# A fused attention, feed-forward and routed-expert kernel: rows scattered with at most two transfers under way, a product tile between one and the next

## The chip, the cores and the metric

The kernel runs on one core of one Trainium2 chip. The metric is the device time of one execution in microseconds (us): 1329.07 us, the median of 3 runs from 1328.17 to 1332.26.

## What is computed

Eight sequences of 1024 rows with 256 features. Each row is normalized (xn) and two branches are added to x: a transformer block (sliding-window attention with 16 heads, then a feed-forward part with 1024 hidden units) and a layer of eight experts of which each row goes through the one with the highest score.

```python
def _L0_attn_ref(x, Wq, ...):
    a = sliding_window_attn(x, Wq, bq, Wk, bk, Wv, bv, Wo, bo)
    h = layer_norm(a + x, g1, b1)
    f = gelu(h @ W1 + c1) @ W2 + c2
    return layer_norm(f + h, g2, b2)

def _L0_ffn_ref(x, gate_w, expert_w):
    scores = einsum('bsh,eh->bse', x, gate_w)
    onehot = one_hot(argmax(scores, -1), 8)
    return x + einsum('bsef,bse->bsf', einsum('bsh,efh->bsef', x, expert_w), onehot)

xn = layernorm(x)
out = x + _L0_attn_ref(xn, ...) + _L0_ffn_ref(xn, ...)
```

## The kernel before

The instruction streams of all five engines are written out by hand, with semaphores between them. The unit of work is a turn, one sequence b of the eight (S = 1024 rows as T = 8 tiles of 128, D = 256). Within a turn the work of b is interleaved with that of b + 1:

- 32 steps of attention (exponentials on ScalarE, selects L500 and L505 on GpSimd, values on TensorE), beside which xn of b + 1 and its queries and keys are made;
- `b_stage`: the output projection and the first normalization of b; its result n1 lies in pool2, which the profile calls `pool`;
- `d_stage`: the feed-forward part of b. First 16 hidden units (`w1_unit`: matmuls L1172, L1173, L1175; gelu on ScalarE L1109; a high part on ScalarE L1068 and a low part on VectorE L855). Between them stand score matmuls of b + 1 (L1265, L1281) whose maxima VectorE takes (L763), and the routing of b + 1: `ranks` on TensorE, `routing_tiles`, `routing_positions` and `routing_experts` on VectorE, which give each row its place `pos` among the rows sorted by expert. Then 8 tiles of the second matmul (L1477, L1478, L1481), each with one or two of the 15 tiles of sorted rows of b + 1: transposes (`sorted_transposes`, L1240), high part (L1032), low part (`xs_low`, L754), expert matmuls, and the store of the result.

The rows of b + 1 are sorted through HBM. `send` on GpSimd issues eight indirect DMAs (L538), each writing the 128 rows of a tile of xn, 1 KB a row, to their places in xs_dram. All eight add to one semaphore, `scat`; `load_sorted` on SyncE waits for its full count (L332) and then loads three tiles at a time (L338). `fetch` (L551) gathers the experts' results of b in the same way, with an addition.

`residual_mlp` on GpSimd prepares the residual of the feed-forward part in place: n1 times g1 for eight tiles (L527, one product tile each, after TensorE's four transposes of n1), then plus c2 + b1 (L530). Each adds one to h_rdy. VectorE waits for all 16 ahead of the first `xs_low` of `d_stage` (L882), since the sum f + h is made there tile by tile (L830).

The order on GpSimd in a turn is: 32 steps of selects (with two accumulating DMAs of b + 1 between them), `fetch(b)`, two `rstd_half`, `residual_attn(b + 1)`, `send(b + 1)`, `residual_mlp(b)`, eight `rstd`. `send(0)` stands in the prologue. The last turn has no `send`, so that there are seven in turns. On SyncE `load_sorted(b + 1, 0)` follows `fill_bo(b + 1)`; behind it stand the second load, the stores of the experts' results and the load of x for b + 2.

Of the kernel before, what the change touches and what calls it, by code (L numbers as in the profile page):

```python
# [54 lines left out]
def build(nc, x, Wq, bq_c, Wk, bk_c, Wv, bv, Wo, bo, g1_c, b1, W1, c1_c, W2, c2, g2, b2, gateT, expT, b1_c, g1_row, out):  # L55
# [4 lines left out]
    T = S // P  # L60
# [3 lines left out]
    TH = T // 2  # L64
# [40 lines left out]
    with ExitStack() as ctx:  # L105
        def sb(name, shape, dt):
            return ctx.enter_context(nc.sbuf_tensor(name, shape, dt))

        def count(name, per, credit=0):
            return Count(ctx.enter_context(nc.semaphore(name)), per, credit)  # L110
# [15 lines left out]
        bc = sb("bc", [P, 6, D], F32)  # L126
# [8 lines left out]
        xn = sb("xn", [P, T, D], F32)  # L135
# [36 lines left out]
        n1 = pool2[:, 0:T * D].rearrange("p (t d) -> p t d", t=T)  # L172
# [42 lines left out]
        onehot = count("onehot", 6)  # L215
        kept = count("kept", 1)
        rank_ps, route = count("rank_ps", 1), count("route", 12)
        scat = count("scat", 16 * T)

        xs_in = [count(f"xs_in{i}", 16 * ((NT // RUN + 1 - i) // 2)) for i in range(2)]  # L220
        y_st = [count(f"y_st{i}", 16 * ((NT + 1 - i) // 2)) for i in range(2)]
# [18 lines left out]
        nT_ps, nT_h, nT_l = count("nT_ps", 4), count("nT_h", 4), count("nT_l", 4)  # L240
        u_ps, gel, g_hi, g_lo = (count(n, 2 * FC) for n in ("u_ps", "gel", "g_hi", "g_lo"))
        h_rdy = count("h_rdy", 2 * T)
# [3 lines left out]
        passed = ctx.enter_context(nc.semaphore("passed"))  # L246
# [16 lines left out]
        def _(sp):  # L263
# [64 lines left out]

            def load_sorted(b, g):
                if g == 0:  # L330
                    sp.wait_ge(scat.sem, scat.at(b, 16 * T))
                    sp.sem_inc(passed, 1)  # L332
                    sp.wait_ge(xnbo_in.sem, xnbo_in.at(b, 16))
                    sp.sem_inc(passed, 1)
                    sp.wait_ge(res_x.sem, res_x.at(b, 16))
                if g >= 2:
                    sp.wait_ge(xs_ps.sem, xs_ps.at(b, RUN * (g - 1)))
                sp.dma_start(xs[:, g % 2 * RUN:g % 2 * RUN + RUN, :],  # L338
                             xs_dram[g * RUN * P:(g + 1) * RUN * P, :].rearrange("(t p) d -> p t d", p=P)).then_inc(xs_in[g % 2].sem, 16)

            def sorted_tiles(b, x_next=True):
                load_sorted(b, 0)
                load_sorted(b, 1)
                for i in range(NT):
                    if i % RUN == RUN - 1 and i // RUN + 2 < NT // RUN:
                        load_sorted(b, i // RUN + 2)
                    sp.wait_ge(y_ev.sem, y_ev.at(b, i + 1))
                    sp.dma_start(ys_dram[i * P:i * P + P, :], ys[:, i % 2, :]).then_inc(y_st[i % 2].sem, 16)
                    if i == 3:
                        max_rows_out(b, 0)  # L350
                    if i == 5:
                        max_rows_in(b, 0)
                    if i == 2 and x_next:
                        load_x(b + 1)
# [67 lines left out]
        def _(pool):  # L422
# [8 lines left out]
            def rstd(b, i, veps, rsd, t=None):  # L431

                if t is None:
                    pool.wait_ge(veps.sem, veps.at(b, 1))
                    nc.gpsimd.tensor_tensor(rs[:, i, :], ve[:, i, :], neghalf[:, :], ALU.pow).then_inc(rsd.sem, 1)
                else:
                    pool.wait_ge(veps.sem, veps.at(b, t + 1))
                    nc.gpsimd.tensor_tensor(rs[:, i, t:t + 1], ve[:, i, t:t + 1], neghalf[:, 0:1],  # L438
                                            ALU.pow).then_inc(rsd.sem, 1)

            def rstd_half(b, hf):

                s = slice(hf * TH, hf * TH + TH)
                pool.wait_ge(ve1.sem, ve1.at(b, hf + 1))
                nc.gpsimd.tensor_tensor(rs[:, 1, s], ve[:, 1, s], neghalf[:, 0:TH], ALU.pow).then_inc(rs1.sem, 1)
# [49 lines left out]
            def band(b, k):  # L495

                pool.wait_ge(ex_done.sem, ex_done.at(b, 2 * k + 2))
                pool.sem_inc(passed, 1)
                p = prob[:, (k + 2) % 3, :, 0:2 * W]
                nc.gpsimd.affine_select(out=p, in_=p, compare_op=ALU.is_ge, fill=0.0, base=0,  # L500
                                        pattern=[[0, 4], [1, 2 * W]], channel_multiplier=-1).then_inc(masked.sem, 1)
                if k in SHARED:
                    return
                p = prob[:, (k + 2) % 3, :, 2 * W:QW]
                nc.gpsimd.affine_select(out=p, in_=p, compare_op=ALU.is_ge, fill=0.0, base=0,  # L505
                                        pattern=[[0, 4], [-1, 2 * W]], channel_multiplier=1).then_inc(masked.sem, 1)

            def residual_xn(b):
                pool.wait_ge(res_cp.sem, res_cp.at(b, 16))
                pool.sem_inc(passed, 1)  # L510
                pool.wait_ge(xn_rdy.sem, xn_rdy.at(b, T))
                nc.gpsimd.dma_start(res_dram[b], xn[:, :, :], accum_op=ALU.add).then_inc(res_x.sem, 16)

            def residual_b2(b):
                pool.wait_ge(res_x.sem, res_x.at(b, 16))
                nc.gpsimd.dma_start(res_dram[b], bc[:, 3:4, :].broadcast_to([P, T, D]), accum_op=ALU.add).then_inc(res_st.sem, 16)

            def residual_attn(b):
                pool.wait_ge(bo_in.sem, bo_in.at(b, 16))
                nc.gpsimd.dma_start(xnbo[:, :, :], xn[:, :, :], accum_op=ALU.add).then_inc(xnbo_in.sem, 16)  # L520

            def residual_mlp(b):

                pool.wait_ge(nT_ps.sem, nT_ps.at(b, 4))
                pool.sem_inc(passed, 1)
                for t in range(T):
                    nc.gpsimd.tensor_tensor(n1[:, t, :], n1[:, t, :], bc[:, 4, :], ALU.mult).then_inc(h_rdy.sem, 1)  # L527
                pool.wait_ge(h_rdy.sem, h_rdy.at(b, T))
                for t in range(T):
                    nc.gpsimd.tensor_tensor(n1[:, t, :], n1[:, t, :], bc[:, 5, :], ALU.add).then_inc(h_rdy.sem, 1)  # L530

            def send(b):

                for t in range(T):
                    if t == 0:
                        pool.wait_ge(route.sem, route.at(b, ROUTE_POS))
                        pool.sem_inc(passed, 1)
                    nc.gpsimd.indirect_dma_start(out=xs_dram[:, :], out_offset=bass.IndirectOffsetOnAxis(ap=pos[:, t:t + 1], axis=0),  # L538
                                                 in_=xn[:, t, :], in_offset=None).then_inc(scat.sem, 16)

            def fetch(b, last):

                pool.wait_ge(kept.sem, kept.at(b, 1))
                pool.sem_inc(passed, 1)
                for sent in y_st:
                    pool.wait_ge(sent.sem, sent.at(b + 1, 0))
                    pool.sem_inc(passed, 1)
                pool.wait_ge(res_in.sem, res_in.at(b, 16))
                pool.sem_inc(passed, 1)
                for t in range(T):  # L550
                    nc.gpsimd.indirect_dma_start(out=res_r[:, t, :], out_offset=None, in_=ys_dram[:, :],  # L551
                                                 in_offset=bass.IndirectOffsetOnAxis(ap=pos_y[:, t:t + 1], axis=0),
                                                 compute_op=ALU.add).then_inc(y_in.sem, 16)

            def turn(b, last):
                for k in range(STEPS):
                    band(b, k)
                    if k == XN_AT - 2 and not last:
                        rstd(b + 1, 0, ve0, rs0)
                    if k == RES_AT and not last:  # L560
                        residual_xn(b + 1)
                    if k == RES_AT + T and not last:
                        residual_b2(b + 1)
                fetch(b, last)
                for hf in range(2):
                    rstd_half(b, hf)
                if not last:
                    residual_attn(b + 1)
                    send(b + 1)
                residual_mlp(b)  # L570
                for t in range(T):
                    rstd(b, 2, ve2, rs2, t)

# [2 lines left out]
            residual_b2(0)  # L576
            residual_attn(0)
            pool.wait_ge(xs_fill.sem, 16)
            send(0)
            pool.wait_ge(prep.sem, N_PREP_D)  # L580
            for b in range(NB - 1):
                turn(b, False)
            turn(NB - 1, True)


# [1035 lines left out]
```

## Time and profile before

| | |
|---|---|
| median of 3 runs | 1329.07 us |
| the profiled execution | 1330.01 us, its span 1328.2 us |
| TensorE busy | 1144.3 us (86%) |
| VectorE, ScalarE, GpSimd busy | 896.7, 728.4, 674.6 us |
| software DMA queue (GpSimd's) | 41.95 MB, 17.2% of 16 engines |
| hardware DMA queue (SyncE's) | 132.43 MB, 34.7% |

The profile is of one execution. Its times are microseconds from the span's start. A group's busy time says how long its instructions ran, a wait says how long an engine stood and what ended it; "remote" and "another core or an unknown queue" are what the profile writes where it finds no instruction that ended just before the semaphore changed. The chain follows the last instruction back, at each step to what released it. PEclk is the granted clock of TensorE as a share of full speed. DMA instructions of GpSimd are shown with the time for writing their descriptors, not that of the transfer.

### The profile page before, as it was taken

The page shows a single profiled execution, that of the slowest core. Times are in us where ns is not written, and L with a number is a line of the kernel's source. Part 1 is how long each engine was busy: PE and PEld are TensorE (multiplying, and loading weights), DVE is VectorE, ACT ScalarE, POOL GpSimd, SP SyncE. Part 2 cuts the span into 40 slices and gives each one's busy share as a digit, 9 for nine tenths or more (in the row PEclk, how much of TensorE's full clock was granted, in tenths as well). Part 3 has the DMA queues.
Part 4 walks back from the last instruction along what each step waited for, and adds up shares of the span by engine and source line. Part 5 has one row for each costly group of instructions (what it writes and reads, how often), then busy time and mean ns, then how long its engine had stood idle before and what let it go on. Part 6 is the DMA issues. An engine that isn't in the chain of part 4 may idle for free.

```text
span 1328.2 us, 32163 instructions
## 1 busy us (share of the span) xinstructions
PE 1144.3 (86%) x11726; PEld 676.5 (51%) x11726; DVE 896.7 (68%) x2105; ACT 728.4 (55%) x1498; POOL 674.6 (51%) x856
## 2 busy tenths in 40 slices
PE   0636898899989999899988999899998999799887
PEld 0323436474546536384455646375364745375346
DVE  8564667676677756686576856677676766776455
ACT  1222675438563575537663485637764386635771
POOL 5410474608743475517744376515745177424861
PEclk9956999999999999999999999899999999999989
DMA  8594279134953369234873259433882349522010
GB/s 275 128 229 143 99 153 198 62 123 130 220 132 108 118 142 205 84 121 130 196 150 108 89 133 223 116 112 114 162 189 77 108 131 239 135 64 99 11 24 33
DMA packets 126230, 176.43 MB, mean 133 GB/s; under 512 B 11104, under 2 KB 95968, under 8 KB 122976
## 3 DMA queue, kind: packets, MB, share of 16 engines
q1 hardware_dynamic: 103168, 132.43, 34.7%
q0 software_dynamic: 22912, 41.95, 17.2%
q8 instruction: 100, 1.64, 0.5%
q14 instruction: 50, 0.41, 0.1%
HBM read 82.85 MB, written 85.07 MB: 126 GB/s over the span
## 4 chain that ended last, share of the span: by engine, by line
PE 61%; DVE 12%; ACT 11%; issue 8%; POOL 5%; another core or an unknown queue 2%; DMA 1%; POOLq 0%; DVEq 0%; ACTq 0%
PE bank L1387 8%; PE bank L1273 7%; PE bank L1172 5%; PE bank L1175 5%; PE bank L1173 5%; PE bank L1265 4%; PE bank L1481 4%; DVE m_sb L763 3%; PE bank L1477 3%; PE bank L1478 3%; PE bank L1204 2%; ACT pool L995 2%; ACT pool L1054 2%; PE bank L1240 2%; ACT bank L1109 2%
## 5 line engine op out<-in xcount | busy, mean ns | idle before, releaser
L1054 ACT ACTIVATE pool<-bank 128x512 f32<-128x512 f32 x512 | 278.9, 599 | 91.8 <-PE bank L1273 89.4
L763 DVE TENSOR_REDUCE m_sb<-bank 128x2 f32<-128x384 f32 x512 | 259.5, 551 | 90.3 <-PE bank L1281 70.8
L500 POOL TENSOR_SCALAR_AFFINE_SELECT pool<-pool 128x512 f32<-128x512 f32 x256 | 190.7, 746 | 129.9 <-ACT pool L1054 88.6
L438 POOL TENSOR_TENSOR rs<-ve,neghalf 128x1 f32<-128x1 f32 x64 | 36.7, 574 | 302.8 <-DVE ve L840 250.8
L1387 PE MATMUL bank<-pool,v_a 128*32 128x256 f32 (+2 forms) x2560 | 156.5, 336 | 12.7 <-POOL pool L505 9.3
L1265 PE MATMUL bank<-k_s,q_s 48*64 48x192 f16 x2048 | 95.6, 261 | 82.4 <-DVE m_sb L763 71.6
L1040 ACT ACTIVATE xn<-bank 128x256 f32<-128x256 f32 x120 | 46.0, 383 | 189.9 <-PE bank L1175 178.2
L1273 PE MATMUL bank<-q_s,k_s 128*128 128x256 f16 (+1 forms) x1024 | 138.5, 275 | 11.0 <-ACT pool L1054 6.3
L855 DVE TENSOR_TENSOR pool<-bank,pool 128x512 f16<-128x512 f32 x128 | 88.1, 688 | 65.6 <-ACT pool L1068 53.9
L505 POOL TENSOR_SCALAR_AFFINE_SELECT pool<-pool 128x512 f32<-128x512 f32 x200 | 130.2, 651 | 0.0
L1109 ACT ACTIVATE bank<-bank,c1c 128x512 f32<-128x512 f32 x128 | 84.7, 662 | 76.2 <-PE bank L1175 38.6
L1265 PEld LDWEIGHTS bank<-k_s,q_s 48*64 48x64 f16 x2048 | 40.3, 107 | 152.5 <-issue 151.3
L1478 PE MATMUL bank<-w_l,pool 128*128 128x256 f16 x512 | 115.6, 273 | 0.0
L1477 PE MATMUL bank<-w_h,pool 128*128 128x256 f16 x512 | 115.6, 273 | 0.0
L551 POOL DMA_INDIRECT res_r<-ys_dram,pos_y x64 | 99.7, 1557 | 18.4 <-issue 18.4
L1273 PEld LDWEIGHTS bank<-q_s,k_s 128*128 128x128 f16 (+1 forms) x1024 | 53.7, 96 | 107.7 <-issue 98.3
L1387 PEld LDWEIGHTS bank<-pool,v_a 128*32 128x32 f32 x2560 | 53.3, 108 | 89.9 <-issue 47.5
L538 POOL DMA_INDIRECT xs_dram<-xn,pos x64 | 63.1, 985 | 66.8 <-DVE own L742 49.4
L1172 PE MATMUL bank<-tr_h,w_h 128*128 128x512 f16 x240 | 94.5, 394 | 0.0
L1173 PE MATMUL bank<-tr_l,w_h 128*128 128x512 f16 x240 | 93.7, 390 | 0.0
L775 DVE TENSOR_TENSOR pool<-pool,keep 128x512 f32<-128x512 f32 x56 | 39.3, 703 | 80.1 <-ACT pool L1054 80.1
L1068 ACT ACTIVATE pool<-bank 128x512 f16<-128x512 f32 x128 | 76.6, 598 | 3.8
(174 smaller groups left out, 2444.5 us busy)
## 6 DMA issues: line engine op xcount, KB each, us to landing
pair_dram<-pool SPq DMA_DIRECT2D x96, 256.0 KB
xn<-xs_dram SPq DMA_DIRECT2D x40, 384.0 KB, 3.8
ys_dram<-xn SPq DMA_DIRECT2D x120, 128.0 KB, 1.8
q_s<-pair_dram SPq DMA_DIRECT2D x32, 384.0 KB
k_s<-pair_dram SPq DMA_DIRECT2D x32, 384.0 KB
x_sb<-in_L_attn_x SPq DMA_DIRECT2D x8, 1024.0 KB, 7.5
res_dram<-in_L_attn_x SPq DMA_DIRECT2D x8, 1024.0 KB, 7.1
res_dram<-xn POOLq DMA_DIRECT2D x8, 1024.0 KB, 7.8
```

What stands on the lines that cost most here:

```text
L500: nc.gpsimd.affine_select(out=p, in_=p, compare_op=ALU.is_ge, fill=0.0, base=0, pattern=[[0, 4], [1, 2 * W]], channel_multiplier=-1).then_ ...
L505: nc.gpsimd.affine_select(out=p, in_=p, compare_op=ALU.is_ge, fill=0.0, base=0, pattern=[[0, 4], [-1, 2 * W]], channel_multiplier=1).then_ ...
L763: nc.vector.tensor_reduce(m_sb[:, 4 * g + par:4 * g + 4:2, t], max_bank(j, par)[:, 0:2 * WIN].rearrange("p (h c) -> p h c", h=2), AX.X, AL ...
L1054: nc.scalar.activation(prob[:, (k + 2) % 3, par::2, :], score_bank(k, par)[:, :].rearrange("p (h q) -> p h q", h=2), ACT.Exp, scale=EXP_SC ...
L1109: nc.scalar.activation(UB[u % 5][:, :], UB[u % 5][:, :], ACT.Gelu_apprx_tanh, bias=c1c[:, c:c + 1], scale=1.0 / WS).then_inc(gel.sem, 1)
L1172: nc.tensor.matmul(dst, lh[c], rh[c], start=start and c == 0, stop=False)
L1173: nc.tensor.matmul(dst, lh[c], rl[c], start=False, stop=False)
L1265: return nc.tensor.matmul(out[W * n:W * n + W, i * WIN:i * WIN + WIN], q_s[r, 2 * h + par, q:q + W], k_s[r, h, q - W:q + 2 * W], start=i = ...
L1273: return nc.tensor.matmul(out[:, i * QW:i * QW + QW], k_s[r, h, W + t * P:W + t * P + P], q_s[r, 2 * h + par, t * P:t * P + QW], start=Tru ...
L1387: mm = nc.tensor.matmul(OB[hf][32 * hl:32 * hl + 32, a - hf * HALF:z - hf * HALF], v_a[:, t, 4 * g + hl, :], prob[:, (k + 2) % 3, hl, q0:q ...
L1477: nc.tensor.matmul(dst, gH[hf][:, f, s], w2_h[:, f], start=f == 0, stop=False)
L1478: nc.tensor.matmul(dst, gH[hf][:, f, s], w2_l[:, f], start=False, stop=False)
```

## The change

`send(b + 1)` in a turn no longer issues its eight scatters in a row. Behind each scatter t comes the product of tile t of sequence b, taken out of `residual_mlp(b)`. From the third scatter on GpSimd first waits until the scatter two before it has landed. For that the semaphore `scat` is split in two, for even and odd tiles, and SyncE waits for both ahead of its load. The eight additions stay in `residual_mlp`. The prologue's `send(0, first=True)` has neither waits nor products, and in the last turn, which has no `send`, `residual_mlp(b, last)` makes the products itself.

```diff
-        scat = count("scat", 16 * T)
+        scat = [count(f"scat{i}", 16 * TH) for i in range(2)]
 
         xs_in = [count(f"xs_in{i}", 16 * ((NT // RUN + 1 - i) // 2)) for i in range(2)]
         y_st = [count(f"y_st{i}", 16 * ((NT + 1 - i) // 2)) for i in range(2)]
@@ -328,8 +328,9 @@
 
             def load_sorted(b, g):
                 if g == 0:
-                    sp.wait_ge(scat.sem, scat.at(b, 16 * T))
-                    sp.sem_inc(passed, 1)
+                    for sent in scat:
+                        sp.wait_ge(sent.sem, sent.at(b, 16 * TH))
+                        sp.sem_inc(passed, 1)
                     sp.wait_ge(xnbo_in.sem, xnbo_in.at(b, 16))
                     sp.sem_inc(passed, 1)
                     sp.wait_ge(res_x.sem, res_x.at(b, 16))
@@ -519,24 +520,34 @@
                 pool.wait_ge(bo_in.sem, bo_in.at(b, 16))
                 nc.gpsimd.dma_start(xnbo[:, :, :], xn[:, :, :], accum_op=ALU.add).then_inc(xnbo_in.sem, 16)
 
-            def residual_mlp(b):
-
-                pool.wait_ge(nT_ps.sem, nT_ps.at(b, 4))
-                pool.sem_inc(passed, 1)
-                for t in range(T):
-                    nc.gpsimd.tensor_tensor(n1[:, t, :], n1[:, t, :], bc[:, 4, :], ALU.mult).then_inc(h_rdy.sem, 1)
+            def product(b, t):
+                if t == 0:
+                    pool.wait_ge(nT_ps.sem, nT_ps.at(b, 4))
+                    pool.sem_inc(passed, 1)
+                nc.gpsimd.tensor_tensor(n1[:, t, :], n1[:, t, :], bc[:, 4, :], ALU.mult).then_inc(h_rdy.sem, 1)
+
+            def residual_mlp(b, last):
+
+                if last:
+                    for t in range(T):
+                        product(b, t)
                 pool.wait_ge(h_rdy.sem, h_rdy.at(b, T))
                 for t in range(T):
                     nc.gpsimd.tensor_tensor(n1[:, t, :], n1[:, t, :], bc[:, 5, :], ALU.add).then_inc(h_rdy.sem, 1)
 
-            def send(b):
+            def send(b, first=False):
 
                 for t in range(T):
                     if t == 0:
                         pool.wait_ge(route.sem, route.at(b, ROUTE_POS))
                         pool.sem_inc(passed, 1)
+                    if t >= 2 and not first:
+                        pool.wait_ge(scat[t % 2].sem, scat[t % 2].at(b, 16 * (t // 2)))
+                        pool.sem_inc(passed, 1)
                     nc.gpsimd.indirect_dma_start(out=xs_dram[:, :], out_offset=bass.IndirectOffsetOnAxis(ap=pos[:, t:t + 1], axis=0),
-                                                 in_=xn[:, t, :], in_offset=None).then_inc(scat.sem, 16)
+                                                 in_=xn[:, t, :], in_offset=None).then_inc(scat[t % 2].sem, 16)
+                    if not first:
+                        product(b - 1, t)
 
             def fetch(b, last):
 
@@ -567,7 +578,7 @@
                 if not last:
                     residual_attn(b + 1)
                     send(b + 1)
-                residual_mlp(b)
+                residual_mlp(b, last)
                 for t in range(T):
                     rstd(b, 2, ve2, rs2, t)
 
@@ -576,7 +587,7 @@
             residual_b2(0)
             residual_attn(0)
             pool.wait_ge(xs_fill.sem, 16)
-            send(0)
+            send(0, first=True)
             pool.wait_ge(prep.sem, N_PREP_D)
             for b in range(NB - 1):
                 turn(b, False)
```

## Rows read from the trace of the kernel before

**Rows 1.** The page: busy time, share of the span, instructions of each engine.

```profile
PE 1144.3 (86%) x11726; PEld 676.5 (51%) x11726; DVE 896.7 (68%) x2105; ACT 728.4 (55%) x1498; POOL 674.6 (51%) x856
```

**Rows 2.** The page: the chain that ended last, shares of the span.

```profile
PE 61%; DVE 12%; ACT 11%; issue 8%; POOL 5%; another core or an unknown queue 2%; DMA 1%; POOLq 0%; DVEq 0%; ACTq 0%
```

**Rows 3.** The same chain in order of time: start, length (us), what; three of seven.

```profile
241.12 2.27 another core or an unknown queue
...
1001.49 4.84 another core or an unknown queue
...
1153.90 4.44 another core or an unknown queue
```

**Rows 4.** Waits, whole run: who waited for whom, us in total, times, longest.

```profile
ACT bank L1109 <- remote: 32.0, 7, 4.9
...
DVE m_sb L763 <- remote: 18.6, 9, 3.3
```

**Rows 5.** Timeline, GpSimd, one turn: start, length, engine, line, operation, tiles, [idle before].

```profile
689.64 1.07 POOL L538 DMA_INDIRECT xs_dram<-xn,pos  x1 [6.45 <-DVE own L742]
...
698.67 0.97 POOL L538 DMA_INDIRECT xs_dram<-xn,pos  x1 [0.30 <-issue]
699.67 5.50 POOL L527 TENSOR_TENSOR pool<-pool,bc 128x256 f32<-128x256 f32 x8
...
705.24 5.52 POOL L530 TENSOR_TENSOR pool<-pool,bc 128x256 f32<-128x256 f32 x8
```

**Rows 6.** Timeline of the same turn, the other engines.

```profile
694.82 0.36 PE L1265 MATMUL bank<-k_s,q_s 48*64 48x192 f16 x8
...
696.10 0.59 PE L1175 MATMUL bank<-tr_h,w_l 128*128 128x512 f16 x2
...
697.40 0.59 PE L1175 MATMUL bank<-tr_h,w_l 128*128 128x512 f16 x2
...
699.73 1.02 DVE L763 TENSOR_REDUCE m_sb<-bank 128x2 f32<-128x384 f32 x2 [2.38 <-remote]
...
700.90 0.36 PE L1265 MATMUL bank<-k_s,q_s 48*64 48x192 f16 x8 [2.91 <-DVE m_sb L763]
...
701.10 0.66 ACT L1109 ACTIVATE bank<-bank,c1c 128x512 f32<-128x512 f32 x1 [4.47 <-remote]
701.25 0.92 SPq L338 DMA_DIRECT2D xn<-xs_dram  x2
...
705.59 0.40 PE L1265 MATMUL bank<-k_s,q_s 48*64 48x192 f16 x8
...
708.79 0.36 PE L1265 MATMUL bank<-k_s,q_s 48*64 48x192 f16 x8
...
711.93 0.36 PE L1265 MATMUL bank<-k_s,q_s 48*64 48x192 f16 x8 [1.27 <-DVE m_sb L763]
...
712.33 0.44 PE L1240 MATMUL bank<-ident,xn 128*128 128x128 f32 x2
...
713.56 0.41 DVE L754 TENSOR_TENSOR pool<-bank,pool 128x256 f16<-128x256 f32 x1
```

**Rows 7.** Windows: stretch, length, busy us (instructions) by engine, PEclk, DMA share, GB/s.

```profile
690.00:696.00 6.00, 5.53 (x46) 2.38 (x45) 4.49 (x9) 4.43 (x7) 4.61 (x5) 1.00 0.25 90
696.00:702.00 6.00, 3.09 (x26) 1.29 (x24) 1.72 (x3) 1.47 (x4) 5.24 (x7) 1.00 0.24 87
702.00:708.00 6.00, 6.00 (x32) 2.25 (x31) 3.89 (x7) 4.41 (x8) 5.92 (x10) 0.72 0.39 131
355.00:360.00 5.00, 5.00 (x44) 4.59 (x42) 2.24 (x7) 1.91 (x8) 4.09 (x4) 1.00 1.13 313
```

**Rows 8.** Timeline, GpSimd: the first and the fourth gather of a turn.

```profile
351.82 1.67 POOL L551 DMA_INDIRECT res_r<-ys_dram,pos_y  x1 [0.17 <-issue]
...
357.49 1.53 POOL L551 DMA_INDIRECT res_r<-ys_dram,pos_y  x1 [0.30 <-issue]
```

**Rows 9.** SyncE's two loads of sorted rows (L338) of this turn.

```profile
DMA to landing us min/median/max: 3.0/3.3/3.7
```

## The prediction

> **What bounds the kernel now.** I first read the busy shares: TensorE is at 86% of the span [rows 1], so time must be looked for where it stands still. The chain that ended last is 61% TensorE, and 2% of it, some 26 us, is "another core or an unknown queue" [rows 2]. There is only one core, so this deserves a look. In order of time the chain shows one such piece of 2.3 to 4.8 us in each of seven turns, 152 us apart, where the feed-forward's first matmuls run [rows 3]. The wait table names its two sides: ScalarE's gelu (L1109) stood 32.0 us in 7 waits and VectorE's maxima (L763) 18.6 us in 9, released by nobody the profile can name [rows 4]. The longest is 4.9, the mean of ScalarE's 4.6: it is the same wait every turn.
>
> The timeline of one turn shows what is late. GpSimd's eight scatters start at 689.64 and 698.67, the first and the last [rows 5]. TensorE's score matmuls of 694.82 and the hidden units whose last matmuls start at 696.10 and 697.40 are over by about 698, yet VectorE's reduction of those scores starts at 699.73 and the gelu of the finished unit at 701.10 [rows 6]. TensorE's work is done and its consumers are told 3 to 4 us late. VectorE goes on 0.09 us after the last scatter's instruction ends (698.67 + 0.97 = 699.64); ScalarE goes on 0.15 us before SyncE, which waits for the landing of all scatters, issues its load at 701.25 [rows 5, 6]. So the release coincides with the end of the scatter train, and the trouble begins only around its fifth scatter: the six microseconds before 696 have TensorE busy 5.53 of 6.00, the six after it 3.09 [rows 7]. Then TensorE, having waited 2.91 us, runs at a lower granted clock: 0.72 over 702 to 708, a mix of its levels 2.4 and 1.2 GHz [rows 6, 7]. This is a time coincidence repeated seven times; what inside the chip holds the signals back, no row tells.
>
> What it costs is read from the score steps. Undisturbed ones are 3.20 and 3.14 us apart (705.59, 708.79, 711.93), so 3.17; the two disturbed ones take 6.08 and 4.69 (694.82, 700.90, 705.59) [rows 6]. Excess: 10.77 - 6.34 = **4.43 us a turn**, 31.0 us over seven.
>
> **The change, part by part.**
> *Spacing.* In seven turns a product (L527) stands behind each scatter. Eight products take 5.50 us, 0.69 each [rows 5]. Scatters now follow each other at (698.67 - 689.64)/7 = 1.29 us, of which 0.97 is the instruction and 0.30 a gap. With the product between, the step is at least 0.97 + 0.69 = 1.66 (the gap hides behind the product) and at most 1.96 (it stays). I take a gap of 0.17, which a GpSimd indirect DMA behind a select had [rows 8]: 0.03 + 0.97 + 0.69 + 0.17 = 1.86. So the last scatter starts 7 x (1.86 - 1.29) = 4.0 us later against the first (2.6 to 4.7).
>
> *The added waits.* Scatter t waits for the landing of t - 2. From the last scatter's start to SyncE's load are 2.58 us [rows 5, 6], which bounds issue to landing from above. Two steps of 1.66 or more are 3.3 us, so six waits a turn end before the instruction is due: cost nothing. What the semaphore instructions themselves take is less than 0.05 each, since the gather of 351.82 stands behind four waits and started 0.17 after the select [rows 8]; the product that runs meanwhile covers it, and without that cover it would be 6 x 0.05 = 0.3 a turn. Even today 2.58/1.29 = 2 transfers are under way, so **the limit itself binds nothing; only the spacing is new**.
> The Trainium skill (DMA: Bandwidth & Descriptors, "Anatomy of one DMA — SWDGE (gpsimd) path") gives a fixed cost of about 2.0 us and bytes/436e3, an estimate of 2.3 us for 128 KB, most of it the write receipt from the target memory. By it, too, the waits are free and a limit of two changes nothing in how much is under way, which speaks against this change: a queue that is too long cannot be what it mends. The trace agrees (2.58 at most); what the time would be if nothing but the limit counted is the third rival below.
>
> *Products earlier.* Their own wait, for the transposes of n1, is over by then: the positions that the scatters wait for come behind VectorE's low part of hidden unit 2, which TensorE computes after the last of these transposes. The eight additions (L530) follow the last product. GpSimd's work is the same sum; the additions end after 7 x 1.86 + 0.97 + 0.69 + 5.5 = 20.2 us from the first scatter, where it is 705.24 + 5.52 - 689.64 = 21.1 now [rows 5]. VectorE waits for them ahead of its first low part of the sorted rows (L754, at 713.56, 23.9 from the first scatter [rows 6]). With 4.4 us saved it would want that at 19.5 and gets it at 20.2. Behind that wait stand the low part and the first residual sum; the low part is needed only by the expert matmuls behind a whole W2 tile, some 2.9 us after L1240. Cost nothing; if that cover is gone, 0.7.
>
> *SyncE.* Two waits for one are register-sized. But its load of sorted rows moves with the last scatter: issued 11.6 us after the first scatter, landed 3.0 later, 14.6 [rows 6, 9], now 14.6 + 4.0 = 18.6. TensorE wants it at L1240, 712.33 - 689.64 = 22.69 after the first scatter [rows 6]: a cover of 8.1 us today. If 4.43 us of stall go, TensorE is there at 18.26, and waits 0.35 us. So **the cover is just used up**. With the step at 1.66 no wait is left; at 1.96 it is 14.6 + 4.7 - 18.26 = 1.0.
>
> *Where the stall goes.* This is the part that no row of before shows: scatters 1.86 us apart. The nearest rows are (a) the first four scatters of each train, which leave TensorE 5.53 of 6.00 busy [rows 7], and (b) the eight gathers (L551), which move the same rows, start every 1.89 us ((357.49 - 351.82)/3 [rows 8]) and leave TensorE busy 5.00 of 5.00 at a DMA share above 1 [rows 7]. The ends are a saving of all 4.43 and a loss of 4.0 (rival two). I take all of it, because the spacing then equals that of (b), the nearer row.
>
> The sum: 4.43 - 0.35 = 4.08 a turn, x 7 = 28.6 us. The prologue's scatters are untouched. What follows in the turn is a chain of matmuls, set by its own work and by no fixed moment, so the gain passes on. The profiled execution took 1330.01 us (span 1328.2 and 1.8 around it), 0.94 over the median. 1330.01 - 28.6 - 0.94 = 1300.5; I say **1300.5**. Within this case the ends are 31.0 saved (1298) and, with a wait of 1.0 us for the sorted rows and behind it again the clock's price of 4.69 - 3.17 = 1.5, (4.43 - 2.5) x 7 = 13.5 saved (1315).
>
> **The rivals.**
> 1. *The stall is only shortened.* TensorE's signals are held behind each scatter and let go in the product's pause. For it: two consumers are released at different moments, 1.4 us apart, so some do get through. Against it: the first four scatters hold nothing. A step loses one pause and keeps the clock: half of 4.43 saved, 15.5 us, 1314.
> 2. *The train's end decides* (the other side). The hold begins in the train and ends only when the last scatter has landed, as it does in all seven turns. The train grows by 4.0 us, TensorE stands through it: 4.0 x 7 = 28 us more, 1357. It decides from the point where the fifth scatter still starts the hold at an unchanged moment; if the hold begins as much later as the fifth scatter does (4 x 0.57 = 2.3), 1.7 a turn is left, 1341. Against it: row (b).
> 3. *It does not do what it says.* The limit binds nothing; if the hold belongs to something else in that stretch (or to a number of scatters, whatever their distance), it keeps its length and place. TensorE then reaches L1240 at 22.7 with the rows there at 18.6: 1329, give or take 2.
>
> **How the numbers follow.** The forecast's case has 0.50, the first rival 0.18, the second 0.17, the third 0.12, and 0.03 stays for an unforeseen loss. The likeliest case's own range is 1298 to 1315. The range for 8 in 10 reaches over it, rival one and rival three: 1297 to 1332; what it leaves out is rival two. A measurement of this kernel tells about 0.3% (4 us) from no change. Faster by more: 0.50 + 0.18 = 0.68. Within it: 0.12 and 0.01 of the unforeseen, 0.13. Slower: 0.17 and the other 0.02, 0.19.
>
> **What would show it.** Right: no waits of L1109 and L763 without a named releaser in the seven turns; score steps of 3.2 throughout; no granted clock below 1 there; scatters 1.7 to 2.0 apart with products between; SyncE's load of sorted rows 15.6 after the first scatter; a short wait, 0 to 1 us, of L1240 for it; the "unknown" share of the chain near the prologue's alone. Wrong: unnamed waits that end with the last scatter, now near 15.5 us after the first (rival two); unnamed waits of one to two microseconds spread over the train (rival one); the same 4.5 us (rival three); or L1240 waiting over 1 us and the clock falling behind it.

## The result and the profile after

The changed kernel took 1322.40 us, the median of 18 runs (1314.27 to 1330.69), and the kernel before, run beside it, 1333.49 (1328.17 to 1339.18). The ratio is 0.9922 with a 95% interval of 0.9902 to 0.9942: some 11 us less, where 28.6 were forecast. The forecast of 1300.5 also started from a kernel before at 1329.07, which is 4.4 us below its median here. The profiled executions say much the same: 1317.31 (span 1315.5) against 1330.01, 12.7 less. The profiled 1317.31 is one of the shortest of its kernel, 5 us under the median.

The page of the changed kernel, busy time and the chain that ended last (engines only); they answer to [rows 1, 2]:

```profile
PE 1143.2 (87%) x11726; PEld 678.2 (52%) x11726; DVE 896.9 (68%) x2105; ACT 729.7 (55%) x1498; POOL 678.8 (52%) x856
...
PE 56%; DVE 12%; POOL 10%; issue 8%; ACT 7%; DMA 5%; SPq 0%; another core or an unknown queue 0%; POOLq 0%; DVEq 0%; ACTq 0%
```

The unnamed share has gone from 2% to 0%, DMA's from 1% to 5% and GpSimd's from 5% to 10%: the chain now runs through the scatters, the products between them and the load behind them. Where engines stand for these, the wait table of the seven turns (225 to 1170 us) tells: who waited for whom, us in total, times, longest. It answers to [rows 4].

```profile
DVE pool L765 <- POOL pool L536: 13.2, 7, 2.7
...
PE bank L1251 <- DMA xn<-xs_dram: 10.5, 7, 2.5
...
POOL xs_dram L547 <- DMA xs_dram<-xn,pos: 3.3, 3, 1.4
```

No wait in this stretch is left without a named releaser. In its place TensorE's first transposes of the sorted rows (L1251, L1240 before) wait for SyncE's load in all seven turns, 1.5 us on average, and three scatters wait for a landing. GpSimd's timeline of the turn that [rows 5] show:

```profile
680.65 1.07 POOL L547 DMA_INDIRECT xs_dram<-xn,pos  x1 [6.45 <-DVE own L753]
681.75 0.74 POOL L527 TENSOR_TENSOR pool<-pool,bc 128x256 f32<-128x256 f32 x1
...
687.48 1.00 POOL L547 DMA_INDIRECT xs_dram<-xn,pos  x1 [1.12 <-DMA xs_dram<-xn,pos]
...
689.41 0.98 POOL L547 DMA_INDIRECT xs_dram<-xn,pos  x1 [0.17 <-issue]
...
695.15 1.00 POOL L547 DMA_INDIRECT xs_dram<-xn,pos  x1 [0.17 <-issue]
...
697.00 5.49 POOL L536 TENSOR_TENSOR pool<-pool,bc 128x256 f32<-128x256 f32 x8
```

Here the first, fourth, fifth and eighth scatter are shown. The gap ahead of a scatter that waits for nothing is the 0.17 that was taken. The product between two scatters takes 0.74, not 0.69, so a step is 1.93 (687.48 to 689.41), not 1.86. The fourth scatter waited 1.12 us for the landing of the second, which had been issued 4.8 us before. The last one starts 14.50 after the first here; it is 13.5 in the four turns without such a wait, 14.1 and 14.8 in the other two with one. And the other engines' timeline of the same turn, beside [rows 6]:

```profile
697.75 0.91 SPq L339 DMA_DIRECT2D xn<-xs_dram  x2
...
698.43 0.36 PE L1276 MATMUL bank<-k_s,q_s 48*64 48x192 f16 x8 [1.23 <-DVE m_sb L774]
...
700.95 0.66 PE L1251 MATMUL bank<-ident,xn 128*128 128x128 f32 x2 [2.05 <-DMA xn<-xs_dram]
...
702.63 0.42 DVE L765 TENSOR_TENSOR pool<-bank,pool 128x256 f16<-128x256 f32 x1 [2.45 <-POOL pool L536]
...
706.09 0.36 PE L1276 MATMUL bank<-k_s,q_s 48*64 48x192 f16 x8
```

SyncE's load goes out 2.60 us after the last scatter, and TensorE starts on its rows 3.20 later, having stood 2.05 us. Behind that the next scores start 5.14 us after the transposes (706.09 - 700.95), where they took 3.64 in the kernel before (712.33 in [rows 6] to 715.97). The windows of the changed kernel show why (stretch, length, busy us of PE, PEld, DVE, ACT, POOL, then PEclk, DMA share, GB/s), first in the scatter train, then behind the load:

```profile
686.60:692.60 6.00, 5.96 (x49) 2.53 (x47) 4.33 (x9) 4.74 (x9) 4.72 (x6) 1.00 0.12 44
...
700.00:703.00 3.00, 2.05 (x10) 1.58 (x11) 0.55 (x2) 0.38 (x1) 2.48 (x4) 0.61 0.45 155
```

At about the place in the turn where TensorE was busy 3.09 of six microseconds before [rows 7] it is busy 5.96 of 6.00: the hold (TensorE's matmuls done, their consumers told late) is gone. But having stood 1.23 and then 2.05 us it runs on at a granted clock of 0.61 over these three microseconds, a mix of 1.2 and 2.4 GHz.

The whole account over seven turns, from the start of each first scatter. The transposes start after 159.0 us in sum before (22.38 to 23.94) and after 138.2 now (19.22 to 20.71): 20.8 less. From there to the next scores it takes 35.2 in sum against 25.5: 9.7 of it are given back. That leaves 11.1, and the spans differ by 12.7; the other 1.6 us I have not located.

### The profile page after: what moved, and what is told of

Its sections match the earlier page's. It is cut to its first block, busy times and chain, and to the rows that moved or that the text cites. A ratio compares the mean times of both kernels' runs of the same rounds, so it can differ in the third digit from the quotient of the medians.

```text
span 1315.5 us, 32213 instructions
## 1 busy us (share of the span) xinstructions
PE 1143.2 (87%) x11726; PEld 678.2 (52%) x11726; DVE 896.9 (68%) x2105; ACT 729.7 (55%) x1498; POOL 678.8 (52%) x856
## 3 DMA queue, kind: packets, MB, share of 16 engines
q8 instruction: 100, 1.64, 0.5%
## 4 chain that ended last, share of the span: by engine, by line
PE 56%; DVE 12%; POOL 10%; issue 8%; ACT 7%; DMA 5%; SPq 0%; another core or an unknown queue 0%; POOLq 0%; DVEq 0%; ACTq 0%
PE bank L1398 8%; PE bank L1284 7%; PE bank L1492 4%; PE bank L1183 4%; PE bank L1489 3%; PE bank L1488 3%; PE bank L1184 3%; PE bank L1186 3%; PE bank L1276 3%; POOL pool L527 3%; POOL xs_dram L547 2%; PE bank L1215 2%; DVE m_sb L774 2%; ACT pool L1065 2%; ACT pool L1006 2%
## 5 line engine op out<-in xcount | busy, mean ns | idle before, releaser
L1398 PE MATMUL bank<-pool,v_a 128*32 128x256 f32 (+2 forms) x2560 | 155.7, 335 | 13.2 <-POOL pool L506 9.9
L1489 PE MATMUL bank<-w_l,pool 128*128 128x256 f16 x512 | 122.1, 282 | 0.0
L1488 PE MATMUL bank<-w_h,pool 128*128 128x256 f16 x512 | 121.7, 281 | 0.0
```

What stands on the lines that cost most here:

```text
L1398: mm = nc.tensor.matmul(OB[hf][32 * hl:32 * hl + 32, a - hf * HALF:z - hf * HALF], v_a[:, t, 4 * g + hl, :], prob[:, (k + 2) % 3, hl, q0:q ...
L1488: nc.tensor.matmul(dst, gH[hf][:, f, s], w2_h[:, f], start=f == 0, stop=False)
L1489: nc.tensor.matmul(dst, gH[hf][:, f, s], w2_l[:, f], start=False, stop=False)
```

## Experiments

The theory: spacing alone ends the hold, and what went missing was spent on the sorted rows' late load. The rivals were that the limit of two ends it, or that the hold was only shortened or replaced. The times are medians, the ratios those to the kernel before, run beside them on the same chip. Experiments one to four shared one chip (kernel before 1331.89), five, six, seven and nine a second (1342.26), ten to thirteen a third (1339.27).

**One: the changed kernel without its waits.**

```diff
-                    if t >= 2 and not first:
-                        pool.wait_ge(scat[t % 2].sem, scat[t % 2].at(b, 16 * (t // 2)))
-                        pool.sem_inc(passed, 1)
```

> The changed kernel without the waits between scatters: products still stand behind each scatter, the limit of two under way is gone. Theory spacing (the distance of about 1.93 us alone removes the hold of TensorE's signals): no unnamed waits of the gelu and the maxima, the last scatter 13.5 us after the first in all seven turns (the three landing waits, 3.3 us in all, gone), so 1 to 4 us less than the changed kernel, ratio to the kernel before 0.989 to 0.992. Rival limit (the waits do it): the unnamed waits return, at 3 to 4.5 us a turn, and the time is 1330 to 1360, ratio 1.00 or above.

1314.60 us, ratio 0.9867 (0.9844 to 0.9891). That is better than the 0.989 to 0.992 that was expected. No unnamed wait in the turns, the first step 2.02 and all others 1.91 to 1.94, the last scatter at +13.5 in all seven turns. So the spacing ends the hold alone, and the limit isn't needed for it. The load is still late:

```profile
PE bank L1248 <- DMA xn<-xs_dram: 9.1, 7, 2.2
```

Six of the waits are 1.07 to 1.30 us, one 2.24, where the load itself landed late.

**Two: the limit without the spacing**, all eight products behind the last scatter. Here and in three, four and six only this table differs (scatter: products behind it):

```diff
+BEHIND = {7: [0, 1, 2, 3, 4, 5, 6, 7]}
...
                     if not first:
-                        product(b - 1, t)
+                        for i in BEHIND.get(t, ()):
+                            product(b - 1, i)
```

> The limit alone: the scatters wait for the landing of the one two before, and all eight products follow the last scatter as in the kernel before. Theory spacing: two steps of 1.29 us are 2.58, a landing takes up to 2.58, so the waits hardly stretch the train (step 1.3 to 1.4 us) and the hold stays: unnamed waits of 3 to 4.5 us a turn, ratio 0.995 to 1.01. Rival limit: the unnamed waits go, the train is 9 to 10.5 us long, the sorted rows land ahead of TensorE, and the time falls by all of the stall, 31 us, ratio 0.977.

1332.48 us, ratio 0.9997 (0.9975 to 1.0020): no change. But neither for the reason that my third rival gave nor as expected: both theories put down ahead of this run are wrong. Its GpSimd timeline, one turn:

```profile
694.53 1.07 POOL L548 DMA_INDIRECT xs_dram<-xn,pos  x1 [6.43 <-DVE own L755]
695.91 0.99 POOL L548 DMA_INDIRECT xs_dram<-xn,pos  x1 [0.30 <-issue]
697.84 0.97 POOL L548 DMA_INDIRECT xs_dram<-xn,pos  x1 [0.93 <-DMA xs_dram<-xn,pos]
699.99 0.98 POOL L548 DMA_INDIRECT xs_dram<-xn,pos  x1 [1.18 <-issue]
701.27 0.97 POOL L548 DMA_INDIRECT xs_dram<-xn,pos  x1 [0.30 <-issue]
703.19 0.97 POOL L548 DMA_INDIRECT xs_dram<-xn,pos  x1 [0.95 <-DMA xs_dram<-xn,pos]
704.47 0.97 POOL L548 DMA_INDIRECT xs_dram<-xn,pos  x1 [0.30 <-issue]
706.38 0.97 POOL L548 DMA_INDIRECT xs_dram<-xn,pos  x1 [0.94 <-DMA xs_dram<-xn,pos]
707.37 5.51 POOL L528 TENSOR_TENSOR pool<-pool,bc 128x256 f32<-128x256 f32 x8
712.97 5.50 POOL L537 TENSOR_TENSOR pool<-pool,bc 128x256 f32<-128x256 f32 x8
```

The limit does bind here. A scatter that waits starts 3.2 us after the one two before it (703.19 - 699.99), not 2.58, so every second step becomes 1.9. Over the seven turns:

```profile
DVE pool L767 <- POOL pool L537: 33.9, 7, 5.8
POOL xs_dram L548 <- DMA xs_dram<-xn,pos: 28.2, 25, 2.5
```

The hold is gone here too: TensorE is busy 5.97 of the six microseconds from 700.5, no wait in the turns is unnamed, and the transposes start 29.4 us earlier in sum. But products and additions now come behind a train that takes 11.0 to 13.1 us, and VectorE's wait for the additions (L767) stands 4.8 us a turn. From the transposes to the next scores it takes 53.6 us in sum instead of 25.5, which gives 28.1 of the 29.4 back. A new wait has taken the old one's place, and the median is what it was. (The profiled execution is one of the long ones, 1342.01.)

**Three: the first four scatters close**, then a product behind the fourth to seventh, four behind the last; no waits.

```diff
+BEHIND = {3: [0], 4: [1], 5: [2], 6: [3], 7: [4, 5, 6, 7]}
```

> No waits, four scatters back to back, then one product behind each of the fourth to the seventh, the last four products behind the eighth. The last scatter starts 3 x 1.29 + 4 x 1.93 = 11.6 us after the first, 1.9 less than in the changed kernel. Theory rate (the hold grows only while scatters stay 1.29 apart beyond the fourth): no unnamed waits, the sorted rows land at 17.3, ahead of TensorE's 18.25, no wait and no fall of the granted clock there: all of 31 us, about 1300, ratio 0.975 to 0.980. Rival backlog (four close ones already leave a backlog that later ones at 1.93 do not let drain): unnamed waits of 1 to 4 us a turn, ratio 0.985 to 1.00.

1302.54 us, ratio 0.9784 (0.9759 to 0.9809), the best of this chip. One turn of it:

```profile
674.44 1.07 POOL L545 DMA_INDIRECT xs_dram<-xn,pos  x1 [6.45 <-DVE own L752]
...
678.40 0.98 POOL L545 DMA_INDIRECT xs_dram<-xn,pos  x1 [0.30 <-issue]
...
680.31 1.00 POOL L545 DMA_INDIRECT xs_dram<-xn,pos  x1 [0.17 <-issue]
...
686.07 0.98 POOL L545 DMA_INDIRECT xs_dram<-xn,pos  x1 [0.17 <-issue]
...
688.65 0.91 SPq L340 DMA_DIRECT2D xn<-xs_dram  x2
...
692.21 0.36 PE L1275 MATMUL bank<-k_s,q_s 48*64 48x192 f16 x8 [1.23 <-DVE m_sb L773]
692.61 0.44 PE L1250 MATMUL bank<-ident,xn 128*128 128x128 f32 x2
```

The last scatter starts at +11.6, the load goes out at +14.2, and TensorE's transposes start 18.17 us after the first scatter with no wait for rows, at full clock (1.00 in the windows behind it): that is the forecast's 18.26. The wait of 1.23 us for the maxima stands there as it did before (1.27 [rows 6]); by itself it costs no clock.

**Four: scatters in close pairs**, two products behind each pair; no waits.

```diff
+BEHIND = {1: [0, 1], 3: [2, 3], 5: [4, 5], 7: [6, 7]}
```

> No waits, scatters in pairs 1.29 apart, two products between pairs: the same mean rate as the changed kernel, with 2.6 us between pairs; the last scatter starts about 12.9 us after the first, 0.6 earlier. Theory rate: no unnamed waits; the sorted rows land near 18.6, a wait of about 0.4 us, ratio 0.980 to 0.988. Rival distance (each scatter must stand alone): part of the unnamed waits returns, 1 us or more a turn, ratio above 0.990.

1308.16 us, ratio 0.9816 (0.9786 to 0.9846). No hold. The last scatter starts at +13.04 and TensorE waits a mere 0.40 to 0.63 us ahead of the transposes. Two turns of it, then the windows behind those transposes:

```profile
699.79 0.41 PE L1250 MATMUL bank<-ident,xn 128*128 128x128 f32 x2 [0.40 <-DVE pool L865]
703.66 0.36 PE L1275 MATMUL bank<-k_s,q_s 48*64 48x192 f16 x8
```

```profile
850.25 0.41 PE L1250 MATMUL bank<-ident,xn 128*128 128x128 f32 x2 [0.59 <-DMA xn<-xs_dram]
855.53 0.36 PE L1275 MATMUL bank<-k_s,q_s 48*64 48x192 f16 x8
```

```profile
699.80:703.80 4.00, 3.93 (x40) 3.13 (x44) 2.16 (x5) 0.38 (x1) 2.38 (x4) 1.00 0.15 46
850.25:854.25 4.00, 4.00 (x22) 2.89 (x23) 1.12 (x3) 0.38 (x1) 2.19 (x4) 0.58 0.11 38
```

With 0.40 (which the profile puts down to VectorE) the granted clock stays 1.00 and the next scores start 3.87 us later; with 0.59 it is 0.58 and they start 5.28 later. Six of the seven turns of this profile, all with 0.54 or more, show 5.28. So a wait of half a microsecond for the rows, behind the one of 1.2 for the maxima, came with 1.64 us more in clock. The profiled execution is the longest of six (1314.16, the others from 1302.30); how many turns of the others pay that price is not on record. In experiments three, four and one the medians grow with the place of the last scatter: +11.6, +13.04, +13.54, and 1302.5, 1308.2, 1314.6 us.

**Six: six close scatters**, one product behind the sixth and the seventh, the rest behind the last; no waits.

```diff
+BEHIND = {5: [0], 6: [1], 7: [2, 3, 4, 5, 6, 7]}
```

> No waits, six scatters back to back, then one product behind the sixth and one behind the seventh, the other six behind the eighth. The last starts 5 x 1.29 + 2 x 1.93 = 10.3 us after the first. Theory count (the hold needs about five close ones, as in the kernel before, where it begins 5.7 us after the first): unnamed waits return, shorter than before since two pauses let signals out, 1 to 3 us a turn, ratio 0.985 to 0.995. Rival whole train (the hold needs all eight close ones): none, ratio 0.975 to 0.980, like experiment three.

1324.52 us, ratio 0.9859 (0.9828 to 0.9890), 23 us over experiment five on the same chip, and its transposes start 23.0 us later in sum than five's. The hold is back in part (waits of the whole run; 3.3 us of VectorE's are the prologue's train of eight, which this experiment leaves as it is):

```profile
ACT bank L1119 <- remote: 14.9, 8, 3.1
...
DVE m_sb L773 <- remote: 9.6, 8, 3.3
```

One turn of it:

```profile
690.15 0.96 POOL L545 DMA_INDIRECT xs_dram<-xn,pos  x1 [0.30 <-issue]
...
692.05 0.99 POOL L545 DMA_INDIRECT xs_dram<-xn,pos  x1 [0.17 <-issue]
...
693.18 0.56 DVE L773 TENSOR_REDUCE m_sb<-bank 128x2 f32<-128x384 f32 x1 [0.32 <-remote]
693.86 0.66 ACT L1119 ACTIVATE bank<-bank,c1c 128x512 f32<-128x512 f32 x1 [1.72 <-remote]
693.97 0.98 POOL L545 DMA_INDIRECT xs_dram<-xn,pos  x1 [0.17 <-issue]
```

VectorE and ScalarE go on before the eighth scatter is even issued, in all seven turns, here 3.0 and 3.7 us after the start of the sixth (690.15), the last close one. So the hold does not wait for the end of the train. When exactly it ends is open: in the kernel before ScalarE goes on 2.4 us after the start of the last close scatter (701.10 - 698.67 [rows 5, 6]) and here 3.7 after it, so the landing of the last close one does not set the moment alone, and the seventh scatter, one product behind, may have prolonged it.

**Seven: the kernel before with plain transfers** in place of the indirect scatters, with the same bytes and from the same engine. What this kernel leaves out is the sorting: the rows go to HBM in their old order, so that the experts' results are wrong. It is for timing alone.

```diff
-                    nc.gpsimd.indirect_dma_start(out=xs_dram[:, :], out_offset=bass.IndirectOffsetOnAxis(ap=pos[:, t:t + 1], axis=0),
-                                                 in_=xn[:, t, :], in_offset=None).then_inc(scat.sem, 16)
+                    nc.gpsimd.dma_start(xs_dram[t * P:t * P + P, :], xn[:, t, :]).then_inc(scat.sem, 16)
```

> The kernel before with its eight scatters replaced by eight plain DMAs of GpSimd that write each tile of xn to consecutive rows (left out: the sorting of the rows, so the experts' branch works on unsorted rows). Same bytes, same queue, same place. Theory queue (any train of GpSimd's DMAs to HBM holds TensorE's signals): unnamed waits of gelu and maxima as before, 3 to 5 us a turn, time as before. Rival indirect (it is the address list or the row descriptors of the scatter): no unnamed waits, time lower by about 31 us, ratio 0.975 to 0.985.

1297.23 us, ratio 0.9653 (0.9611 to 0.9696):

```profile
669.79 1.68 POOL L538 DMA_DIRECT2D xs_dram<-xn  x3 [6.19 <-DVE pos L737]
671.92 2.68 POOL L538 DMA_DIRECT2D xs_dram<-xn  x5 [0.46 <-issue]
...
688.21 0.44 PE L1239 MATMUL bank<-ident,xn 128*128 128x128 f32 x2
```

Eight transfers 0.53 us apart, closer than ever, and nothing is held: the transposes start at +18.42 in every turn. Each lands 2.0 to 3.3 us after its issue, so some four are under way at once, twice as many as with the scatters. So neither these bytes nor the number under way make the hold. That it takes indirect transfers is likely but not fully shown: this train is over after 3.8 us, when a train of scatters has reached its fourth and holds nothing either. A plain train as long as that of the scatters was not run.

**Five, nine, ten to thirteen: is VectorE's wait for the additions covered?** In five (on three), nine (on two) and ten (on the changed kernel) the wait is moved behind the low part that it stands ahead of; eleven and twelve are the changed kernel and three once more, thirteen is five once more.

```diff
-                dve.wait_ge(h_rdy.sem, h_rdy.at(b, 2 * T))
-                dve.sem_inc(passed, 1)
                 for t in range(T):
                     for i in tiles_at(t):
                         if not last:
                             xs_low(b + 1, i)
+                    if t == 0:
+                        dve.wait_ge(h_rdy.sem, h_rdy.at(b, 2 * T))
+                        dve.sem_inc(passed, 1)
```

> Experiment three (products from the fourth scatter on, no waits) with VectorE's wait for the eight additions moved from ahead of the first low part of the sorted rows to behind it. In experiment three VectorE still stood 10.3 us in seven such waits, 1.6 at most. Theory covered (my prediction's step: the low part is needed only behind a whole W2 tile): no change, ratio 0.976 to 0.981. Rival exposed (the wait delays the first residual sum or the expert matmuls): 3 to 8 us less, ratio 0.971 to 0.975.

1301.53 us, ratio 0.9687 (0.9659 to 0.9715), beside a kernel before that was 10 us slower here than on the first chip. Against three's 1302.54 that tells nothing apart, which is why thirteen and twelve were run together.

> Experiment two (the limit alone, all products behind the last scatter) with VectorE's wait for the additions moved behind the first low part. In experiment two the unnamed waits were gone, yet the time was that of before, and VectorE stood 33.9 us in seven waits for the additions. Theory place taken (that wait took the stall's place through the low part): most of the gain appears, 10 to 25 us, ratio 0.981 to 0.993; the residual sum still waits. Rival (the loss lies elsewhere, in the scatters' own waits): ratio 0.997 to 1.003.

1323.72 us, ratio 0.9850 (0.9816 to 0.9884), against 1332.48 for two (0.9997, on the other chip): the place of the wait was part of the price there. The rest stays, as VectorE's first residual sum, the next that needs the additions, now waits 29.2 us in 7 times for them.

> The changed kernel with VectorE's wait for the additions moved behind the first low part of the sorted rows. In the changed kernel VectorE stood 13.2 us in seven such waits, 2.7 at most. Prediction's step (covered by the W2 tile behind L1240's place): the same time as the changed kernel beside it, within 0.3%. Rival exposed: up to 13 us less, 1%.

1323.02 us, ratio 0.9873 (0.9852 to 0.9893).

> The changed kernel itself, for a comparison on one chip. Both theories: 1315 to 1325, since the wait for the sorted rows (1.0 to 2.5 us a turn) and the granted clock behind it hold it back, whatever the chip does to the kernel before.

1321.96 us, ratio 0.9866 (0.9846 to 0.9887). Ten and eleven differ by 1.1 us: in the changed kernel VectorE's wait (16.0 us in 7 here) costs nothing that these runs can tell.

> Experiment three again, beside the changed kernel. Theory cover (the missing gain of the changed kernel is the wait for the sorted rows, 10.5 us in the profile, the clock behind it, and the scatters' own late landings): 14 to 22 us less than the changed kernel, ratio of the two 0.984 to 0.990. Rival (the 28.6 us were never there; experiment three only had a good chip): less than 8 us between them.

1303.23 us, ratio 0.9739 (0.9712 to 0.9766): 18.7 us under the changed kernel on the same chip. Of these, 16.8 lie between the first scatter of a turn and the scores behind the transposes (157.5 us in sum against eleven's 174.3), which is where the account above looks for them.

> Experiment five again, beside experiment three. Theory covered: within 0.3% of it. Rival exposed: 3 to 8 us less than experiment three.

1303.41 us, ratio 0.9729 (0.9711 to 0.9747). Thirteen's scores follow the transposes after 3.64 us in every turn and twelve's after 3.75 to 3.98, 1.4 us in sum, yet the times are the same to 0.2 us: covered there too.

The best version is therefore three: the scatters that hold nothing stay close, the products come from the fourth on, and there is no limit. It beats the kernel before by 2.2% on the first chip and 2.6% on the third.

## Why the prediction was right in its direction and wrong in its size

*The hold, right.* Its place, its price and its cure were as forecast: no unnamed wait in the seven turns, score steps of 3.1 to 3.2 throughout the train, and TensorE at its transposes 18.24 us after the first scatter once its wait is taken off (sum 138.2 less 10.5, by seven), against 18.26 forecast. Experiment three gives nearly the whole amount back: its transposes start 30.9 us earlier in sum, and its median is 29.4 under the kernel before beside it, where step one said 31.0. (Its scores behind the transposes come 4.0 us later in sum, which its time shows only in part: the account is good to some 4 us.) That fells rivals one and two, and the loss that rival two priced never began. Choosing the gathers as the nearest row was right. (Of the 18.6 us of VectorE's unnamed waits 3.3 belong to the prologue, not to the turns; the price was read from the score steps and does not rest on them.)

*The limit, wrong as a rule and not free in this kernel.* "The limit itself binds nothing" rested on 2.58 us from the last scatter to SyncE's load. GpSimd's own restart comes 3.2 us after the issue, so a limit of two does bind at 1.29 apart (experiment two), and it ends the hold by itself. Rival three fell with that: a kernel with the limit alone keeps its time only because the additions come late. In the changed kernel two steps are 3.86, and 39 of the 42 waits are over when they come; the other three, for a late landing, took 0.8 to 1.4 us, each passed on to the train's end, 3.3 in sum where the forecast had nothing. In experiment eleven, the same kernel, four turns had a late one and the trains end 5.6 us later in sum than at 13.54 each. The Trainium skill (DMA: Bandwidth & Descriptors, "Anatomy of one DMA — SWDGE (gpsimd) path") gives a fixed cost plus bytes by a rate, 2.3 us as an estimate for these 128 KB. The trace comes near it for most (2.6 us from the last scatter to the load that waits for it, 3.2 to GpSimd's own restart) and disagrees for some: the fourth scatter of the turn above starts 4.8 us after the second, for whose landing it waited. For a wait between two transfers the late ones count. What makes them late, no run tells. Experiment one took 1314.6 us and the changed kernel 1322.0 and 1322.4, on other chips; so the waits cost perhaps 7 us of the 17 that are missing, and that was not measured side by side.

*The sorted rows, the step that failed.* The forecast had "waits 0.35 us" a turn. It measured 1.5 us and a clock behind it, and went wrong in three terms. The step was 1.93, not 1.86, since a product alone takes 0.74: last scatter at 13.54, not 13.02, load out at 16.13, rows at 19.2, not 18.6, so the wait is 1.0 to 1.2 in the four turns where no scatter is late. In the three with a late one it is 1.61, 2.05 and 2.47. And the clock was left out of the forecast's case: from the transposes to the next scores it is 5.14 to 5.28 us in six of seven turns and 3.62 in one, against 3.64, which is 9.7 us in sum. Together (10.5 + 9.7)/7 = 2.9 us a turn instead of 0.35. The windows behind the transposes of the first five turns of the changed kernel show the clock, in the third figure from the end of each line (the last two turns have 0.52 and 0.64):

```profile
249.20:252.20 3.00, 3.00 (x21) 2.34 (x19) 0.42 (x1) 0.38 (x1) 1.12 (x2) 0.65 0.00 1
400.80:403.80 3.00, 3.00 (x16) 2.14 (x15) 0.42 (x1) 0.00 (x0) 0.42 (x1) 0.51 0.02 5
553.20:556.20 3.00, 3.00 (x37) 2.39 (x35) 1.92 (x6) 0.69 (x3) 0.25 (x1) 1.00 0.00 0
701.60:704.60 3.00, 3.00 (x19) 2.22 (x17) 0.42 (x1) 0.38 (x1) 0.88 (x2) 0.58 0.02 6
854.90:857.90 3.00, 3.00 (x17) 2.08 (x15) 0.42 (x1) 0.00 (x0) 0.00 (x0) 0.53 0.00 0
```

The case's upper end, 1315, had both of these, a wait of 1.0 and 1.5 of clock, and the profiled 1317.3 lies just behind it. The median, 1322.4, lies 7 us behind it; 4.4 of these are the kernel before, which was slower beside it than in the three runs that the forecast started from. The mistake was to price the wait with no clock behind it where the cover was used up: small errors of the step, all to one side, made a wait of one microsecond, and the clock added 1.64 to it.

*The additions, right.* They cost nothing in the changed kernel (ten and eleven), though VectorE waits for them 13.2 us. The cover is gone where they come behind a whole train of scatters (experiment two).

## What to carry to other kernels

A wait that no instruction releases, repeated at one place of every turn, is worth pricing as a loss of its own and curing at its cause. But the cure needs only as much as the cause does: here four of the eight scatters may stay close, and every spacing beyond that comes out of the cover of the transfer behind the train. Where a sum leaves a cover of about zero, forecast the wait together with the clock that TensorE loses behind it.

## What the runs showed of the hardware that was not expected

- A train of eight indirect scatters 1.29 us apart, or of six (experiment six), goes with a hold: ScalarE and VectorE go on late behind TensorE's matmuls (ScalarE stands up to 4.9 us), and ScalarE is let go 2.4 us after the start of the last close one with eight, 3.7 with six. Four close ones, pairs, eight at 1.93 apart, or eight with every second step at 1.9 or more (experiment two) hold nothing, nor do eight plain transfers of the same bytes 0.53 us apart. What inside the chip does it stays open. Of five close ones no run tells, and neither a plain train as long as that of the scatters nor scatters issued by another engine were tried.
- The price of the lower clock is nearly fixed, 1.64 us at most in the step behind the transposes, after a wait of 0.54 as after one of 2.47. It is not paid every time: of six turns of experiment one with a wait of 1.07 to 1.30 us three paid it (scores 5.10 to 5.27 us behind the transposes) and three didn't (3.61).
- The kernel before ran at 1331.9, 1342.3 and 1339.3 us on three chips, while three and its repeat took 1302.5 and 1303.2 and the changed kernel 1322.4 and 1322.0. A ratio to the kernel before thus holds for its chip; 0.9922 and 0.9866 are the same changed kernel.
